# Where the units of score maxima stand among the attention steps of a perceiver layer

**Trace summary.** How to read it: one execution, slowest core, us unless ns; L and a number is a source line. 1 busy time by engine, 2 the same in 40 slices (tenths; PEclk the granted TensorE clock), 3 DMA queues, 4 the chain that set the end, 5 groups by cost and what they waited for, 6 DMA issues and landing times.

```text
span 328.5 us, 6076 instructions; the slowest of 8 cores (322.9 to 328.5 us)
## 1 busy us (share of the span) xinstructions
PE 303.2 (92%) x2493; PEld 182.4 (56%) x2493; DVE 214.7 (65%) x310; ACT 184.9 (56%) x251; POOL 40.7 (12%) x67
## 2 busy tenths in 40 slices
PE   7989999999789898898898898888999999899996
PEld 2678777883445455454454454444555545465554
DVE  2783988878758688787668788887820023656251
ACT  2656454330557676777657687778778841820132
POOL 7524372000170000020000000000000000000000
PEclk9999999999969999999879999999999999965999
DMA  7733342216945523998242454100000000000000
GB/s 205 211 112 114 108 133 64 66 49 141 139 125 82 96 50 50 200 356 148 52 83 48 66 99 80 18 2 0 2 3 0 2 2 0 0 2 0 0 1 18
DMA packets 9740, 24.01 MB, mean 73 GB/s; under 512 B 3000, under 2 KB 5624, under 8 KB 8280
## 3 DMA queue, kind: packets, MB, share of 16 engines
q1 hardware_dynamic: 9424, 23.35, 30.7%
q10 hardware_dynamic: 288, 0.27, 0.5%
HBM read 10.67 MB, written 0.13 MB: 33 GB/s over the span
## 4 chain that ended last, share of the span: by engine, by line
PE 70%; DVE 13%; issue 12%; DMA 2%; ACT 1%; POOL 1%; POOLq 0%; SPq 0%
PE ps L610 20%; PE ps L543 14%; PE ps L596 12%; DVE pm L1041 10%; PE ps L527 7%; PE ps L514 6%; PE ps L505 2%; PE ps L795 2%; PE ps L536 2%; DMA ctx_raw<-in_ctxT 2%; PE ps L495 2%; PE ps L806 1%; POOL rstd L395 1%; PE ps L687 1%; ACT qall L827 0%
## 5 line engine op out<-in xcount | busy, mean ns | idle before, releaser
L1041 DVE TENSOR_REDUCE pm<-ps 128x2 f32<-128x1024 f32 (+1 forms) x160 | 155.2, 1007 | 39.2 <-PE ps L543 39.0
L906 ACT ACTIVATE pT<-ps 128x1024 f32<-128x1024 f32 x128 | 124.3, 1024 | 46.1 <-PE ps L596 46.1
L543 PE MATMUL ps<-kslot,qall 51*128 51x512 f32 x276 | 74.5, 440 | 12.9 <-DVE pm L1041 12.5
L610 PE MATMUL ps<-pT,vall 128*17 128x256 f32 x1024 | 70.6, 396 | 0.0
L596 PE MATMUL ps<-qall,kslot 51*128 51x256 f32 x512 | 60.0, 315 | 1.7 <-ACT qall L827 1.7
L596 PEld LDWEIGHTS ps<-qall,kslot 51*128 51x128 f32 x512 | 43.2, 191 | 31.4 <-issue 19.0
L543 PEld LDWEIGHTS ps<-kslot,qall 51*128 51x128 f32 x276 | 35.8, 190 | 26.6 <-DVE pm L1041 23.3
L610 PEld LDWEIGHTS ps<-pT,vall 128*17 128x17 f32 x1024 | 24.0, 98 | 31.3 <-issue 15.0
L505 PE MATMUL ps<-identb 128*128 128x512 bf16 x129 | 35.2, 409 | 2.2 <-POOL identb L381 2.2
L440 POOL CAST mt<-nm 128x4 fp32r<-128x4 f32 x8 | 1.5, 190 | 172.7 <-DVE nm L1046 172.7
L505 PEld LDWEIGHTS ps<-identb 128*128 128x128 bf16 x129 | 12.4, 103 | 16.2 <-issue 5.3
(11 more groups left out here) (188 smaller groups left out, 272.7 us busy)
## 6 DMA issues: line engine op xcount, KB each, us to landing
kslot<-kp SPq DMA_DIRECT2D x72, 128.0 KB, 4.0
ctx_raw<-in_ctxT SPq DMA_DIRECT2D x8, 512.0 KB, 3.4
kslot<-kp SPq DMA_DIRECT2D x42, 64.0 KB, 2.3
gu<-in_guT SPq DMA_DIRECT2D x1, 2304.0 KB, 8.5
wd<-in_downT SPq DMA_DIRECT2D x1, 1152.0 KB, 12.0
kslot<-kp SPq DMA_DIRECT2D x12, 32.0 KB, 1.9
bc<-in_rows SPq DMA_DIRECT2D x1, 288.0 KB, 3.8
wk_sb<-in_Wk SPq DMA_DIRECT2D x1, 256.0 KB, 2.7
```

The lines of the kernel that those rows point to most:

```text
L543: return pe.matmul(ps[:, bank, :], qall[rows, pair, qt * P:(qt + 1) * P], kslot[half_slot(pair, kc // 4)][rows, kc % 4 * CH:(kc % 4 + 1) * ...
L610: m = pe.matmul(ps[32 * i:32 * i + HD + 1, 7, 0:T], vall[:, 2 * pair + i // 2, 2 * u + i % 2, :], pT[s % PROBS][:, i, :], start=u == 0, st ...
L906: act.activation(pT[s % PROBS][:, :, :], ps[:, 2 * (s % 2):2 * (s % 2) + 2, :].rearrange("p a (j t) -> p (a j) t", j=2), ACT.Exp, scale=SC ...
L1041: dve.tensor_reduce(pm[:, first:first + blocks], ps[:, bank:bank + blocks, :], AX.X, ALU.max).then_inc(sem("unit_read"), 1)
```

**Old kernel.**

- median of 3 runs: 332.41 us (332.15 to 332.97)
- profiled execution: its time, span of its slowest core: 330.24 us, 328.5 us
- spans of the cores: 322.9 to 328.5 us
- TensorE matmul busy: 303.2 us (92%)
- VectorE busy: 214.7 us (65%)
- ScalarE busy: 184.9 us (56%)
- chain that ended last: PE 70%, DVE 13%, issue 12%

**Task.**

```python
q = query @ Wq + bq                    # 256 queries
kv = context @ Wkv + bkv               # 4096 keys
scores = jnp.einsum('bhid,bhjd->bhij', q, k) * scale
scores = jnp.where(mask[:, None, None, :], -jnp.inf, scores)
attn = jax.nn.softmax(scores, axis=-1)
out = jnp.einsum('bhij,bhjd->bhid', attn, v)
```

**Patch.** Before, each unit had a step, spread evenly over the first 108 steps, and stood behind that step's scores (ahead of them at the start of a pair); some steps held two units. After, a unit has a step and a spot in a pair of steps: one behind the first scores, one behind the second, a third behind both weighings where the count of blocks is behind its even course, and one behind each turning of maxima. The number of blocks and the work on them are the same. The turn units fall due one step later (at the end of the loop one step earlier).

```diff
-M_STEPS = STEPS - STEPS_PAIR - 4
+M_STEPS = 110
...
-    while at < total or turned < PAIRS:
-        step = at * M_STEPS // total if at < total else max(M_STEPS, STEPS_PAIR * (turned + 1) + 3)
+    def add(step, spot):
+        nonlocal turned, at
         wide = len(units) % 2 == 0
-        if turned < PAIRS and step >= STEPS_PAIR * (turned + 1) + 3 and (not wide or at == total):
-            add("turn", turned, 0, step)
+        due = turned < PAIRS and step >= min(STEPS_PAIR * (turned + 1) + 4, STEPS + 2)
+        if due and (not wide or at == len(left)):
+            units.append(("turn", turned, 0))
             turned += 1
-            continue
-        pair, b = left[at]
-        n = 2 if wide and at + 1 < total and left[at + 1][0] == pair else 1
-        add(pair, b, n, step)
-        at += n
-    return units, steps
+        elif at < len(left):
+            pair, b = left[at]
+            n = 2 if wide and at + 1 < len(left) and left[at + 1][0] == pair else 1
+            units.append((pair, b, n))
+            at += n
+        else:
+            return
+        places.append((step, spot))
+
+    for step in range(0, STEPS + 4, 2):
+        add(step, "scores")
+        add(step, "both")
+        if at < len(left) * (step + 2) // M_STEPS:
+            add(step, "weighed")
+        if step % STEPS_PAIR == STEPS_PAIR - 2 and step < STEPS - 2:
+            add(step, "turned")
+    return units, places
...
+            def units_at(step, spot):
+                for n, place in enumerate(UNIT_PLACE):
+                    if place == (step, spot):
+                        unit(n)
...
             for s in range(0, STEPS + 4, 2):
 
-                boundary = s % STEPS_PAIR == 0 and 0 < s < STEPS
-                if boundary:
-                    for n in STEP_UNITS[s]:
-                        unit(n)
                 if s < STEPS:
                     scores(s)
-                if not boundary:
-                    for n in STEP_UNITS[s]:
-                        unit(n)
+                units_at(s, "scores")
                 if s < STEPS:
                     scores(s + 1)
-                for n in STEP_UNITS[s + 1]:
-                    unit(n)
-                if M_STEPS <= s < STEPS:
-                    pe.wait_ge(sem("unit_read"), LAST_UNIT[PAIRS - 1] + 1)
+                units_at(s, "both")
+                if s < STEPS and UNIT_PLACE[LAST_BLOCKS][0] < s:
+                    pe.wait_ge(sem("unit_read"), LAST_BLOCKS + 1)
                     for _ in range(WARM["last"]):
                         max_block(PAIRS - 1, 1, 5)
                 if 2 <= s <= STEPS:
                     weigh(s - 2)
                     weigh(s - 1)
+                units_at(s, "weighed")
                 if s % STEPS_PAIR == STEPS_PAIR - 2 and s < STEPS - 2:
                     turn_max(s // STEPS_PAIR + 1)
+                    units_at(s, "turned")
                     keep_warm(WARM["turn"], 1)
```

More of the change, by code:

```diff
@@ L62 @@
 WOVEN = 4 * (NCH - 3) + 4
-M_STEPS = STEPS - STEPS_PAIR - 4
+M_STEPS = 110
 def make_units():
[L69 to L73, removed]
+    units, places = [], []
     first = [(p, b) for p, c0, c1 in FIRST_PIECES for b in range(CB * c0, CB * c1)]
@@ L77, in make_units @@
     for pair, b in first[0:early:2]:
-        add(pair, b, 2, None)
+        units.append((pair, b, 2))
+        places.append(None)
     left = first[early:]
     left += [(p, b) for p in range(2, PAIRS) for b in range(BLOCKS)]
-    turned, at, total = 0, 0, len(left)
-    while at < total or turned < PAIRS:
-        step = at * M_STEPS // total if at < total else max(M_STEPS, STEPS_PAIR * (turned + 1) + 3)
+    turned, at = 0, 0
+    def add(step, spot):
+        nonlocal turned, at
         wide = len(units) % 2 == 0
-        if turned < PAIRS and step >= STEPS_PAIR * (turned + 1) + 3 and (not wide or at == total):
-            add("turn", turned, 0, step)
+        due = turned < PAIRS and step >= min(STEPS_PAIR * (turned + 1) + 4, STEPS + 2)
+        if due and (not wide or at == len(left)):
+            units.append(("turn", turned, 0))
             turned += 1
-            continue
-        pair, b = left[at]
-        n = 2 if wide and at + 1 < total and left[at + 1][0] == pair else 1
-        add(pair, b, n, step)
-        at += n
-    return units, steps
-UNITS, UNIT_STEP = make_units()
+        elif at < len(left):
[14 more added lines that the diff above has]
+    return units, places
+UNITS, UNIT_PLACE = make_units()
 LAST_UNIT = {p: max(n for n, u in enumerate(UNITS) if u[0] == p) for p in range(PAIRS)}
+LAST_BLOCKS = LAST_UNIT[PAIRS - 1]
 TURN_UNIT = {u[1]: n for n, u in enumerate(UNITS) if u[0] == "turn"}
 PIECE_START = {(p, CB * c0) for p, c0, _ in FIRST_PIECES}
-STEP_UNITS = {s: [n for n, at in enumerate(UNIT_STEP) if at == s] for s in range(STEPS + 4)}
-PRE_UNITS = UNIT_STEP.count(None)
+PRE_UNITS = UNIT_PLACE.count(None)
 WARM = {"first": 26, "rows": 2, "between": 2, "lead": 10, "last": 2, "turn": 2, "on": 11, "ln2": 19, "copy": 3, "qv": 8, "ln3": 14}
```

**Forecast.** TensorE, waiting on VectorE's readings, bounds the woven steps; neither engine can go below about 18.0 to 18.5 us per 16 steps. 6.75 x 1.9 = 12.8 us, taken as 12: 332.4 - 12 = 320.4 us, range 313 to 328 us.

**Effect.** Faster: a run takes 3.4% less time than it did.

The changed kernel takes 320.88 us (median of 4 runs, 319.12 to 322.81) against 332.28 us for the kernel before on the same chip (4 runs, 331.27 to 332.97). The ratio is 0.966, with a 95% interval of 0.960 to 0.972: faster by 11.4 us. The profiled execution took 322.81 us, with a span of 321.0 us on its slowest core.

The account below looks back on a forecast made before the run.

Parts of the forecast that it names:

- VectorE is fed more evenly: Woven attention steps: moved units even out VectorE's queue, which was busy 16.1 to 16.2 of 20 us; no separate saving given.
- 18.5 us a pair as TensorE's own need: One pair of heads, 16 steps: the time TensorE would need without its waits for VectorE's readings, 18.5 of 22.3 us.
- some 2 us of waits: One pair of heads: residual waits expected with both engines nearly full and two bank groups between them, giving 20.4 us.
- 1.9 us off each of 6.75 pairs: The 108 woven steps, 6.75 periods of 16 steps: each 1.9 us shorter, 12.8 us in all.
- 3.77 us on the chain: One pair, 134.34 to 156.64 us: TensorE's waits for VectorE's readings, 1.83 + 0.70 + 1.24 us.
- 22.3 us of one pair: The old period: 16 steps from one weighing at 134.34 us to the same place at 156.64 us.
- a denser TensorE would lose clock: Adverse case: granted clock drops in more stretches; with late scores, about 335 us; chance of slower 0.06.
- would make the scores late: Adverse case: third unit behind weighings delays scores and ScalarE's exponentials; 3.8 us of waits return, about 335 us.
- A little should be lost at the pair borders: Pair borders, where units now precede the copying of turned maxima: a small loss, so 12.8 us was taken as 12.

**Why the prediction was right, and where two errors met.**

**The main cause.** TensorE waited for VectorE to read units of maxima (blocks of scores that TensorE fills and VectorE reduces) where units came so close that the bank group of the unit before last hadn't been read yet. In six pairs of heads (16 steps each) at full clock these and the small waits beside them came to 11.1 us before and 5.1 us after, and the six pairs shrank from 131.37 to 125.27 us. TensorE's own work stayed at 120 us in both. With half of every reading left out of the kernel before, and its order untouched, the waits fell to 2.6 us and the six pairs to 122.58 us: the readings, not the order as such, set the old period. The prediction had this mechanism right: nothing is removed, the waits go, and VectorE is fed more evenly (busy 17.5 to 17.7 of 20 us, from 16.1 to 16.2).

**The time was right (320.4 us forecast, 320.9 us measured), but not for the reasons given.** The prediction took 18.5 us a pair as TensorE's own need, let some 2 us of waits stay, and so took 1.9 us off each of 6.75 pairs, 12.8 us, of which it kept 12. The six pairs gave 1.0 us each; with 2.0 us in the first pair the waits gave some 8 us. The step that failed is the size of TensorE's own need. The prediction had the 18.5 us by taking VectorE's 3.77 us on the chain off the 22.3 us of one pair. A chain names one engine at a time, and while it runs through a reading of VectorE, TensorE may be weighing. TensorE's busy time is 20.0 us a pair in both kernels, and the profile before said so already: 17.88 us busy of the 20 us from 120 us on is 19.9 us of 22.3. The table of waits, which counts standing still alone, gives 11.1 / 6 = 1.85 us a pair before and 0.85 after: a gain of 1.9 us a pair would have needed every wait to go. The 22.3 us, too, was the longest of the pairs; the mean of the six is 21.9.

**The granted clock came in from the other side, and that the sum met the time is luck.** The prediction feared that a denser TensorE would lose clock, and that a third unit behind the weighings would make the scores late. Neither came. In the six pairs after, TensorE's only waits are for readings of maxima, and it lost less to the low clock: span times (1 - mean granted clock) fell from 10.7 to 7.1 us a core. The measured 11.3 us of mean span are 7.7 us of fewer waits (6.1 us in six pairs, the rest mostly in the first) and 3.6 us of low clock. The low clock made up for most of what the prediction had too much in the waits, and nothing in the prediction stands for it.

**"A little should be lost at the pair borders" was wrong.** Without the unit behind the turning of maxima the changed kernel's six pairs take 3.4 us longer; 2.6 us of it are six waits of 0.4 us for ScalarE's copies of the turned maxima, which that unit fills.

**No half of the change does it alone.** The third unit behind the weighings, put alone into the kernel before, took 2.6 us from six pairs; all of the change but that place took 2.1 us; both together 6.1 us. A reading of this that wasn't tested by itself: a third unit must find its bank group read, and that takes both a later place and an even course of the two before it. How the gain divides between the even course and the later turn units wasn't tried.

**What stays open.** Why less was lost to the low clock isn't shown, nor where. With only the first 16 steps of the kernel before changed the loss was 7.5 us a core, and the time 328.1 us beside 332.8 us in one run of the kernel before; with only the first 16 steps of the changed kernel put back it was 10.3 us and 326.4 us, in one run. That looks like the first steps. But in the profiles the mean clock from 84 to 130 us, where the cores fall as the steps begin, is 0.90 over the eight cores both before and after, and more than half of what the first of these two kernels lost less in its profile lies behind 250 us, where its edit changes nothing. Six of eight cores of the changed kernel's profile still fell as the steps began: the mean clock from 84 to 130 us is 0.81 to 0.96 on them, which at half speed is 4 to 18 us at the low level (46 us x (1 - clock) x 2). The low level is costly (sixteen weighing matmuls took 1.84 in place of 0.99 us), but neither the sum of TensorE's waits in the first 10 us of the steps (1.9 us on a core before that fell and on one after that did not) nor its busy time ahead of the fall (2.73 of 4 us on two cores after, of which one fell) tells which core falls.

**What to carry to other kernels.**

Take the gain that a better order can bring from the table of what an engine waits for, not from the other engine's share of the chain: here the chain gave 3.77 us a pair and the waits 1.85. Where buffers alternate between a filler and a reader, spread the fillings so that a whole piece of other work stands between a filling and the one that needs the same buffer back: here both kernels alternated the same two bank groups, yet in six pairs of heads one waited 11.1 us and the other 5.1 us. The Trainium skill (Perfetto Trace Analysis, "Optimizing Tensor Performance") asks that independent matmul groups rotate through PSUM banks so that a reading overlaps the next group's matmuls; both kernels here do so, and the waits above remain. And look at the granted clock before and after, by stretch and over several runs: 3.6 of the 11.3 us came with less low clock, and the sum over the span did not say where.

**What was not expected of the hardware.**

The length of a pair of heads at full clock is 120 us for six pairs plus TensorE's waits, to within about 1 us, in all the orders that were tried (119.5 to 121.2 us). Ahead of the fall of the granted clock from 1.00 to 0.5 (the 1.2 GHz level) on core 2 before, TensorE had no wait longer than 0.9 us that the profile shows between 83 and 93 us; the core had been at 1.00 from 66 to 84 us. And two cores of one execution of the changed kernel, both at 1.00 and busy for 2.73 us from 84 to 88 us, parted: by 92 us one had fallen (0.52 from 88 to 92 us) and the other had not.
